# A four-layer attention and feed-forward kernel on one core: the low-rank weight made at the beginning of the third layer, another order at the beginning and at the end of the last layer, and biases added by VectorE

## The chip, the cores and the metric

One core of a Trainium2 chip runs the whole program in one launch. The metric is device microseconds (us) of one execution. Three timed runs of the kernel before gave a median of 1951.28 us (1949.75 to 1956.28). Five engines share the work: TensorE (PE; PEld is its weight load), VectorE (DVE), ScalarE (ACT), GpSimd (POOL), and SyncE (SP), which issues most DMAs. They run their own instruction streams and wait for each other through semaphores.

## The reference

The input x has 8 batches of 56 rows with 128 numbers each; the context has 8 x 1500 x 128. Four layers follow, each an attention and a feed-forward part, each with a layer norm and a residual sum:

```python
x = x + L0_xattn(norm(x), ctx, ctx, ...)       # 16 heads of 8, softmax
x = x + L0_ffn(norm(x), ...)                   # 8 gated steps over the batches
x = x + L1_xattn(norm(x), ctx, ctx, mask, ...) # 16 heads, mask
x = x + L1_ffn(norm(x), Wg, bg, W1, ...)       # 8 experts, top 2
x = x + L2_xattn(norm(x), ctx, ctx, Wq, Wk)    # only the 32 largest scores of a row count
x = x + L2_ffn(norm(x), ...)                   # shared expert and 8 experts, top 2
x = x + L3_xattn(ctx, norm(x), ...)            # 16 heads of 64, keys: context and x itself
x = x + L3_ffn(norm(x), ...)
# L3_ffn: lilora = up_aux @ (lora_up @ (lora_down @ down_aux))
#         x @ W.T + b + x @ lilora.T
```

All arithmetic is in fp32.

## The kernel before

x lies in SBUF as X, 120 partitions by 4 groups: two batches of 56 rows to a group, the second from partition 64 on. Every norm (ln_dve, ln_act, ln_pe) goes VectorE statistics, ScalarE square root, VectorE scaling, TensorE transposes into PM, ScalarE copy to XNT. ln_pe issues dummy matmuls, fill(n), on TensorE ahead of its wait.

The instruction streams of the engines are written out by hand, layer after layer, and each engine runs strictly in its written order; what an engine waits for are counted semaphores. PSUM has eight banks: PS (four), TR (two), PO and PM.

**First queries.** project_q leaves the projected queries in PS, ScalarE (q_act) copies them to QT and raises q_ready, GpSimd (build in queries, or top_queries in the third layer) multiplies QT with a head mask into QP, the operand of the scores of one batch. TensorE waits for q_ready at the end of project_q, runs fill(2) in the second layer or fill(3) in the third, and then waits for GpSimd's q_made1 or qb_ready2 ahead of the first scores. The keys are there by then.

**Expert layers.** moe_pe forms the gate logits of four groups in PO, adds the bias with a one-row matmul (ones by grow) to each, then runs experts one after another: up, GELU on ScalarE, down, and VectorE adds the result into X. In the second of them four one-row matmuls (ones by bs2) add the shared expert's bias to the experts' biases in PM.

**Fourth layer.** After two norms (the sixth on x, the seventh on its result, into XN2) TensorE makes 16 products G3 by LT, one per head, into the four banks of PS; ScalarE copies each to Q3. Then unit_pe begins: it transposes a batch's context (prepare), waits for GpSimd's copies of keys and queries (KTT, QP), computes scores in 13 chunks, and after fill(3) enters a pipeline of 16 units (a batch, 8 of 16 heads). A unit's slot turns its maxima, spreads them, weighs the values of the unit before it (weigh in three parts, with the sums of the exponentials, GpSimd's EA, after the first) and computes the scores of the unit after it. In the drain, the slot behind the last unit, stand the rest of the weighing, sums_spread, fill(4), and project, which joins 16 heads to the output; VectorE adds it to X. The reciprocal of the sums and the product with it are output in unit_dve.

SP's queue loads the next batch's context into NAT when GpSimd has copied four things for the batch before (v3_ready) and ScalarE has turned it.

**End.** TensorE turns the three low-rank factors, makes the low-rank weight by three matmuls, each waiting for ScalarE's copy of the one before, and after the eighth norm adds three matmuls for each of four groups: W, the bias row, the low-rank weight. VectorE adds the sum to X, and two DMAs write the result.

Of the kernel before, what the change touches and what calls it, by code (L numbers as in the profile page):

```python
# [12 lines left out]
ALU = mybir.AluOpType  # L13
# [158 lines left out]
def megakernel(nc, A, scratch, normal, out):  # L172
    ctx = ExitStack()
    with ctx:
# [35 lines left out]
        rows = sb("rows", [1, 5, D])  # L210
        rbv, rbo0, rbos, rbo1, rb3 = (rows[:, i, :] for i in range(5))
        grow = sb("grow", [1, 2, NEXP])
# [16 lines left out]
        bs2 = sb("bs2", [1, D])  # L229
# [116 lines left out]

        def rolled(w, n):

            at = (D - QUAD * n) % D
            return w[:, :, :].rearrange("p a d -> p (a d)")[:, at:at + D]  # L350
# [22 lines left out]
        def _(sp):  # L373
# [5 lines left out]
            sp.wait_ge(S("x_clear"), 1)  # L379
# [92 lines left out]
            sp.wait_ge(S("x_final"), 1)  # L472
            for of, to in halves(out):
                sp.dma_start(to, of).then_inc(S("out_saved"), 16)
            sp.wait_ge(S("out_saved"), 32)
# [4 lines left out]
        def _(pool):  # L480
# [52 lines left out]
            def queries(layer):  # L533
# [25 lines left out]
                build(0, 0)  # L559
                build(1, 1)  # L560
                if layer == 1:
                    pool.wait_ge(S("w_l3s"), 16 * 4)
                    pool.wait_ge(S("crs_made"), 1)
# [19 lines left out]
            load(rb3, row(A["L3_ffn_b"]), "w_col")  # L583
# [30 lines left out]
            load(grow[:, 0, :], row(A["L1_ffn_bg"]), "w_moe1")  # L614
# [6 lines left out]
            load(grow[:, 1, :], row(A["L2_ffn_gb2"]), "w_moe2")  # L621
            load(b2b[:, :], A["L2_ffn_be2"], "w_moe2")
            load(bs2[:, :], row(A["L2_ffn_bs2"]), "w_moe2")

            for dst, src, k in ((w1B, "ln1_w", 128), (b1B, "ln1_b", 128), (w2B, "ln2_w", ROWS), (b2B, "ln2_b", ROWS)):
                load(dst[:, :], A[f"L3_xattn_{src}"].partition_broadcast(k), "w_l3s")
            for dst, src in ((ld_, "lora_down"), (lu_, "lora_up"), (da_, "down_aux"), (ua_, "up_aux")):
                load(dst, A[f"L3_ffn_{src}"], "w_lora")
# [38 lines left out]
            top_queries(0, 0)  # L667
# [17 lines left out]

            pool.wait_ge(S("xn_ready"), 8)
            for a in range(2):
                of = slice(HQ * a, HQ * a + NQ)
                link(pool.tensor_tensor(LN_[:, :, :].rearrange("p (g a) d -> p a g d", a=2)[:, a, :, :], XN2[of, :, :],
                                        w2B[of, :].rearrange("p (a d) -> p a d", a=1).to_broadcast([NQ, NG, D]), ALU.mult))  # L690
            link(pool.tensor_tensor(LN_[:, :, :], LN_[:, :, :],
                                    b2B[0:NQ, :].rearrange("p (a d) -> p a d", a=1).to_broadcast([NQ, NB, D]), ALU.add))
            pool.wait_ge(S("lat_t"), 1)
            pool.wait_ge(S("q3_ready"), NH)
# [28 lines left out]
            for b in range(2):  # L723
                keys_queries(b, b)
                values(b, b)
# [14 lines left out]
        def _(pe):  # L740
# [15 lines left out]
            def rows_pe(layer, start=None):  # L756
# [46 lines left out]
                def scores(i, k):  # L803

                    g, b, j, par = 2 * TILES_B * i + k, 2 * i + k // TILES_B, k % TILES_B, (k // TILES_B) % 2
                    if j == 0:
                        stand(pe, S(f"q_made{layer}"), b + 1)
# [118 lines left out]
            def unit_pe():  # L926
# [30 lines left out]

                def maxima_turn(u, up):
# [13 lines left out]
                def weigh(u, b, up, par, p):  # L972
# [11 lines left out]
                    if p == 0:  # L984
                        sums(u, up)
# [20 lines left out]
                def project():  # L1006

                    y = TR[0:HQ + NQ, 0, 128:256]
                    for h in range(NH):
                        mm = pe.matmul(y, QB[:, h, :, :].rearrange("p a q -> p (a q)")[:, 0:HQ + NQ], M3[:, h, :],  # L1010
# [8 lines left out]
                def slot(ring, i, s):  # L1019
# [7 lines left out]
                    def part(p):  # L1027
                        if not first:
                            weigh(u - 1, bp, (s - 1) % 2, ((s - 1) // 2) % 2, p)
# [20 lines left out]
                    part(1)  # L1050
                    scores(4)
# [14 lines left out]
                    if drain:  # L1066
                        pe.wait_ge(out_made, u - 1 + 2 * PRIME)
# [1352 lines left out]
```

## Time and profile before

| | us or share |
|---|---|
| median of three timed runs | 1951.28 |
| profiled execution | 1952.64 |
| its span, first to last instruction | 1950.7 |
| TensorE busy | 1658.2 (85%) |
| VectorE busy | 1366.4 (70%) |
| ScalarE busy | 1032.9 (53%) |
| GpSimd busy | 717.0 (37%) |
| mean granted TensorE clock | 0.921 |

In a timeline, each row gives its start from the span's beginning, its length, the engine, the line of the kernel, what is written and read, and how many instructions are merged; a bracket gives the engine's idle time ahead of it and what ended that.

### The profile page before, as it was taken

The numbers are of one execution on the slowest core, as the hardware profiler recorded it, in microseconds if no ns is written. First come the engines' busy times: TensorE is split into PE (matmuls) and PEld (weight loads), VectorE is DVE, ScalarE is ACT, GpSimd is POOL, SyncE is SP. The second block draws the span as 40 slices with busy tenths as digits, with TensorE's granted clock in tenths as the row PEclk, the third lists the DMA queues.
The fourth block names the chain that finished last, engine by engine and source line by source line (L and its number), as shares of the span: only waits on it lengthen the run. The fifth ranks groups of instructions, "written<-read, shape, count | busy, mean of one in ns | idle before, by whom it ended". The sixth has DMA issues, their size and how long they took to land.

```text
span 1950.7 us, 33260 instructions
## 1 busy us (share of the span) xinstructions
PE 1658.2 (85%) x11364; PEld 965.2 (49%) x11364; DVE 1366.4 (70%) x2319; ACT 1032.9 (53%) x1529; POOL 717.0 (37%) x337
## 2 busy tenths in 40 slices
PE   5999999899999998667767776777689999999997
PEld 3666666656666665334333343333355345444444
DVE  3666666356556523999999998999922877776764
ACT  3556666466666642555545554555444655555542
POOL 3000040053352201676666766666622322222221
PEclk8999999999999988778787887888879999999998
DMA  3100123011111101101101011010000000000000
GB/s 105 49 33 32 45 92 92 17 48 73 56 63 66 51 1 52 32 5 34 38 1 37 4 33 29 9 37 4 18 1 11 22 17 16 16 16 16 0 0 5
DMA packets 20726, 62.18 MB, mean 32 GB/s; under 512 B 3423, under 2 KB 10640, under 8 KB 20628
## 3 DMA queue, kind: packets, MB, share of 16 engines
q1 hardware_dynamic: 17604, 53.50, 8.1%
q0 software_dynamic: 3024, 7.47, 1.4%
q8 instruction: 50, 0.82, 0.2%
q14 instruction: 48, 0.39, 0.1%
HBM read 48.45 MB, written 12.52 MB: 31 GB/s over the span
## 4 chain that ended last, share of the span: by engine, by line
PE 62%; issue 14%; DVE 13%; ACT 5%; POOL 2%; DMA 2%; DVEq 1%; SPq 1%; ACTq 0%; POOLq 0%
PE TR L830 9%; PE PS L955 8%; PE PS L814 7%; PE PS L1140 5%; DVE m L2173 4%; PE PO L848 4%; PE PM L982 4%; PE PO L982 4%; PE PS L781 3%; PE TR L1343 2%; PE PS L1334 2%; DVE VV L2177 2%; PE PS L776 2%; DVE ACC L2177 2%; DMA CT<-ctx_transposed 2%
## 5 line engine op out<-in xcount | busy, mean ns | idle before, releaser
L1140 PE MATMUL PS<-KTT,QP 128*128 128x500 f32 x336 | 245.4, 890 | 143.7 <-ACT ST L1686 123.7
L660 POOL TENSOR_SCALAR ST<-ST,limit 128x1500 f32<-128x1500 f32 x56 | 227.8, 4068 | 215.4 <-DVE limit L2237 215.4
L1140 PEld LDWEIGHTS PS<-KTT,QP 128*128 128x128 f32 x336 | 91.4, 287 | 267.5 <-issue 150.4
L830 PE MATMUL TR<-ident,ST 112*125 112x112 f32 x1536 | 220.8, 280 | 1.6 <-issue 0.9
L830 PEld LDWEIGHTS TR<-ident,ST 112*125 112x125 f32 x1536 | 192.6, 190 | 59.3 <-issue 57.4
L1508 ACT ACTIVATE ST<-TR 125x448 f32<-125x448 f32 x256 | 138.9, 543 | 149.2 <-PE TR L830 149.2
L2173 DVE MAX8 m<-VV 128x8 f32<-128x750 f32 x224 | 202.8, 926 | 0.0
L1499 ACT ACTIVATE ST<-ST,least_r 112x1500 f32<-112x1500 f32 x128 | 196.7, 1537 | 5.4 <-DVE least_r L1907 5.4
L1593 ACT ACTIVATE ST<-PS 125x448 f32<-125x448 f32 (+1 forms) x208 | 112.5, 543 | 156.6 <-PE PS L955 156.3
L664 POOL TENSOR_TENSOR ST<-ST 128x1500 f32<-128x1500 f32 x56 | 188.7, 3370 | 15.6 <-POOL ST L660 15.6
L536 POOL TENSOR_TENSOR QP<-ACC,hm 128x672 f32<-128x672 f32 x16 | 20.8, 1307 | 457.7 <-PE PS L814 354.6
L955 PE MATMUL PS<-QP,KTT 128*125 128x448 f32 (+1 forms) x416 | 170.3, 545 | 4.8 <-ACT ST L1593 4.3
L1907 DVE CUSTOM_DVE_ANT_1 ST<-PS,none 112x1500 f32<-112x1500 f32 x64 | 110.1, 1721 | 68.5 <-PE PS L814 67.3
L1907 DVE CUSTOM_DVE_ANT_0 ST<-PS,MM 112x1500 f32<-112x1500 f32 x64 | 110.1, 1721 | 67.8 <-PE PS L814 67.8
L718 POOL TENSOR_TENSOR mats<-ST 125x1792 f32<-125x1792 f32 x16 | 65.8, 4111 | 247.4 <-ACT ST L1598 247.4
L814 PE MATMUL PS<-KTT,QP 32*112 32x500 f32 x768 | 142.7, 630 | 3.2 <-DVE least_r L1907 2.3
L1919 DVE COPY ST<-TR 125x448 f32<-125x448 f32 x128 | 79.8, 624 | 87.4 <-PE TR L830 86.2
L1677 ACT ACTIVATE SUB<-PS 128x750 f32<-128x750 f32 x56 | 44.6, 797 | 161.1 <-PE PS L1140 161.1
L2177 DVE MATCH_REPLACE8 VV<-m,VV 128x750 f32<-128x750 f32 x140 | 128.9, 924 | 0.0
L848 PE MATMUL PO<-ST,VV 125*17 125x112 f32 x3072 | 123.5, 263 | 0.0
L1154 PEld LDWEIGHTS TR<-ident,ST 128*125 128x125 f32 x672 | 94.5, 203 | 54.1 <-issue 41.8
L1686 ACT ACTIVATE ST<-PS 128x1500 f32<-128x1500 f32 x56 | 79.5, 1420 | 78.1 <-DVE VV L2209 78.1
(343 smaller groups left out, 3077.1 us busy)
## 6 DMA issues: line engine op xcount, KB each, us to landing
NAT<-in_ctx SPq DMA_DIRECT2D x20, 750.0 KB
CT<-ctx_transposed SPq DMA_DIRECT2D x12, 750.0 KB, 10.6
ctx_transposed<-CT SPq DMA_DIRECT2D x8, 750.0 KB, 3.3
ctx_normal<-NAT SPq DMA_DIRECT2D x8, 750.0 KB
NAT<-ctx_normal SPq DMA_DIRECT2D x8, 750.0 KB
big<-in_L_ffn_W POOLq DMA_DIRECT2D x2, 2048.0 KB, 12.9
ST<-in_ctx SPq DMA_DIRECT2D x4, 750.0 KB
ST<-ctx_transposed SPq DMA_DIRECT2D x4, 750.0 KB, 4.6
```

The costliest lines, as they stand in the source:

```text
L660: pool.tensor_scalar(P[:, k % 2, :], SC[:, k % 2, :], limit[:, k % 2:k % 2 + 1], None, ALU.is_ge).then_inc(S("reached"), 1)
L664: pool.tensor_tensor(P[:, k % 2, :], P[:, k % 2, :], E[:, :], ALU.mult).then_inc(S("p_ready2"), 1)
L814: mm = pe.matmul(PS[0:PAIR, n, 0:500], QP[rows_, par, at:at + PAIR], KTT[rows_, par, n * 500:(n + 1) * 500], start=True, stop=True)
L830: mm = pe.transpose(TR[0:CK, (k + r) % 2, m * PAIR:(m + 1) * PAIR], RP[0:PAIR, k % RING, c * CK:(c + 1) * CK], ident[0:PAIR, 0:PAIR])
L848: mm = pe.matmul(PO[QUAD * m:QUAD * m + VW, 0:PAIR], VP[0:CK, par, 4 * r + m, j, :], PR[0:CK, k % 2, 4 * r + m, :], start=(r == 0), stop=( ...
L955: pe.matmul(o, KTT[:, par, c * CK:c * CK + size(c)], QP[:, par, half * UNIT:(half + 1) * UNIT], start=True, stop=True).then_inc(made, 1)
L982: mm = pe.matmul(o[:, 0:UNIT], V3[0:size(c), par, c, :], SU[0:size(c), up, c, :], start=(c == 0), stop=(c == chunks - 1))
L1140: mm = pe.matmul(PS[:, n, 0:500], QP[:, par, 128 * j:128 * j + 128], KTT[:, par, n * 500:(n + 1) * 500], start=True, stop=True)
L1499: act.activation(RP[0:PAIR, k % RING, :], RP[0:PAIR, k % RING, :], ACT.Exp, scale=-1.0, bias=least_r[:, k % RING:k % RING + 1]).then_inc(S ...
L1907: dve.tensor_tensor_reduce(out=RP[0:PAIR, k % RING, :].rearrange("p (n x) -> p n x", n=ROLLS), in0=PS[0:PAIR, 0:ROLLS, 0:500], in1=mask, s ...
L2173: return mark(dve.max(into[:, 8 * r:8 * r + 8], of))
L2177: return mark(dve.match_replace(out=of, in_to_replace=found[:, 8 * r:8 * r + 8], in_values=of, imm_value=LOWEST))
```

## The change

Six edits, in the order of the program:

- The first batch's query operand of the second and third layers is built by VectorE straight from PSUM; ScalarE copies the queries only after that (semaphore q_first). GpSimd builds the second batch as before.
- In the third layer low_rank replaces fill(3) on TensorE, with VectorE's copies between its matmuls. Its last step adds W, so that one weight holds both.
- Logit biases, the shared expert's bias and the last bias come as broadcast rows (growB, bs2B, b3B) and are added by VectorE; the one-row matmuls go.
- In the fourth layer the context's transposes stand ahead of the sixth norm; eleven of the 16 queries come before the first scores, five after them; GpSimd copies the first batch's queries in two halves.
- In the drain the sums and their spread move ahead, inside the last weighing; project runs in two halves with a wait each, into the other bank of TR; fill(4) goes.
- At the end four matmuls remain, two per bank; VectorE adds in two halves, with two DMAs after each.

```diff
             def queries(layer):   # GpSimd; likewise for the third layer
-                build(0, 0)
+                if layer == 0:
+                    build(0, 0)
+                else:
+                    pool.wait_ge(S("q_first"), 1)
+                    pool.sem_inc(S("q_made1"), 1)
                 build(1, 1)
...
             def q_act(layer):
                 act.wait_ge(S("q_ps"), layer + 1)
+                if layer:
+                    act.wait_ge(S("q_first"), layer)
...
             ln_dve(2, X, XN)
+            dve.wait_ge(S("q_ps"), 2)
+            dve.tensor_tensor(QP[:, 0, 0:ROLLS * 4 * NQ].rearrange("p (n a q) -> p n a q", n=ROLLS, q=NQ),
+                              PS[:, 0:ROLLS, 0:NQ].rearrange("p n (a q) -> p n a q", a=1)
+                              .to_broadcast([D, ROLLS, 4, NQ]),
+                              hm4[:, :].rearrange("p (n a q) -> p n a q", n=1, q=1).to_broadcast([D, ROLLS, 4, NQ]),
+                              ALU.mult).then_inc(S("q_first"), 1)
             dve.wait_ge(S("q_ready"), 2)
...
             ln_pe(4, XN, 3)
             project_q(2)
-            fill(3)
+            low_rank()
             top_pe()
...
+            dve.wait_ge(S("lora_ps"), 4)
+            dve.tensor_tensor(lwT, TR[:, 1, 256:384], tw["L3_ffn_W"], ALU.add).then_inc(S("lora_ready"), 1)
...
-                        pe.matmul(o, rows_of(XNT, g), wg1[:, :], start=True, stop=False)
-                    mm = pe.matmul(o, ones[0:1, 0:ROWS], grow[:, which, :], start=False, stop=True)
+                        mm = pe.matmul(o, rows_of(XNT, g), wg1[:, :], start=True, stop=True)
...
-                link(dve.tensor_copy(lg[:, :, :], PO[0:ROWS, 0:NG * NEXP].rearrange("p (g e) -> p g e", e=NEXP)))
+                link(dve.tensor_tensor(lg[:, :, :], PO[0:ROWS, 0:NG * NEXP].rearrange("p (g e) -> p g e", e=NEXP),
+                                       growB[:, which:which + 1, :].to_broadcast([ROWS, NG, NEXP]), ALU.add))
...
+                    if e == 5 and which:
+                        link(dve.tensor_tensor(X[:, :, :], X[:, :, :], bs2B[:, :].rearrange("p (a d) -> p a d", a=1)
+                                               .to_broadcast([ROWS, NG, D]), ALU.add))
...
+                def query(h):
+
+                    o = query_bank(h)
+                    if h >= 4:
+                        pe.wait_ge(S("q3_ready"), h - 3 if h < PAIRS + 2 else h - 2)
+                    pe.matmul(o[:, 0:T], G3[:, h, :], LT[:, :], start=True, stop=True).then_inc(S("q3_ps"), 1)
...
                 prepare(ring, 0)
-                first_scores_wait(ring.k, 0)
+                ln_pe(6, XN, 1)
+                ln_pe(7, XN2, 2)
+                pe.wait_ge(S("lat_t"), 1)
+                for h in range(PAIRS):
+                    query(h)
+                for h in range(PAIRS, PAIRS + 3):
+                    query(h)
+                pe.wait_ge(used, ring.k)
+                pe.wait_ge(S("v3_ready"), 1 + PRIME)
+                pe.wait_ge(S("qb_ready2"), NB + 1)
                 for c in range(chunks):
                     score(ring, c, 0, 0)
-                fill(3)
+                for h in range(PAIRS + 3, NH):
+                    query(h)
...
                         maxima_turn(u, s % 2)
+                        if first:
+                            pe.wait_ge(S("v3_ready"), 2 + PRIME)
                         scores(0)
...
+            pool.tensor_copy(KTT[:, 0, NK:NK3], LT[:, 0:NQ]).then_inc(S("v3_ready"), 1)
+            for half, sem in ((0, "qb_ready2"), (1, "v3_ready")):
+                of = slice(PAIRS * half, PAIRS * (half + 1))
+                pool.wait_ge(S("q3_ready"), PAIRS * (half + 1))
+                pool.tensor_copy(QP[:, 0, :].rearrange("p (h q) -> p h q", q=NQ)[:, of, :], Q3[:, of, 0:NQ])\
+                    .then_inc(S(sem), 1)
+            values(0, 0)
+            keys_queries(1, 1)
+            values(1, 1)
...
                     part(1)
+                    if drain:
+                        sums(u - 1, (s - 1) % 2)
+
+                        def spread():
+                            pe.wait_ge(out_made, u - 1 + 2 * PRIME)
+                            sums_spread(u - 1)
+
+                        part(2, spread)
+                        project(1, True)
+                        return
...
-                    if drain:
-                        pe.wait_ge(out_made, u - 1 + 2 * PRIME)
-                        sums_spread(u - 1)
-                        fill(4)
-                        pe.wait_ge(out_made, u + 2 * PRIME)
-                        project()
...
+            ln_pe(8, XN, 2)
             pe.wait_ge(S("lora_ready"), 6)
-            ln_pe(8, XN, 2)
             for g in range(NG):
-                o = PS[0:ROWS, 0, g * D:(g + 1) * D]
-                x_ = XNT[:, 128 * g:128 * g + ROWS]
-                pe.matmul(o, x_, tw["L3_ffn_W"], start=True, stop=False)
-                pe.matmul(o, ones[0:1, 0:ROWS], rb3, start=False, stop=False)
-                mm = pe.matmul(o, x_, lwT, start=False, stop=True)
-            mm.then_inc(S("y_last"), 1)
+                mm = pe.matmul(PS[0:ROWS, g // 2, g % 2 * D:g % 2 * D + D], XNT[:, 128 * g:128 * g + ROWS], lwT,
+                               start=True, stop=True)
+                if g % 2:
+                    mm.then_inc(S("y_last"), 1)
...
+            for h in range(2):
+                dve.wait_ge(S("y_last"), h + 1)
+                of = slice(2 * h, 2 * h + 2)
+                dve.tensor_tensor(X[:, of, :], X[:, of, :], PS[0:ROWS, h, 0:2 * D].rearrange("p (g d) -> p g d", d=D),
+                                  ALU.add).then_inc(S("x_final"), 1)
```

## Rows read from the trace of the kernel before

**Rows 1.** Busy time in windows, one batch: us, each engine's busy us, PEclk, DMA

```profile
936.00:1018.00 82.00, 58.23 (x352) 32.02 (x351) 77.26 (x136) 42.63 (x59) 55.58 (x17) 0.83 0.08 23
```

**Rows 2.** Timeline, second layer's first queries: start us, us, engine, line, operation

```profile
393.17 1.42 ACT L1451 ACTIVATE ACC<-PS 128x448 f32<-128x448 f32 x3 [2.61 <-PE PS L1266]
...
394.63 1.77 PE L745 MATMUL PS<-ones,ident 128*128 128x448 f32 x4 [1.50 <-ACT ACC L1451]
...
396.37 1.10 PE L814 MATMUL PS<-KTT,QP 32*112 32x500 f32 x6
```

**Rows 3.** Timeline, fourth layer's beginning: VectorE, GpSimd and the SP queue

```profile
1506.57 0.28 SPq L469 DMA_DIRECT2D NAT<-ctx_normal  x1
...
1513.97 1.09 DVE L2043 TENSOR_TENSOR ACC<-ACC,ST 125x896 f32<-125x896 f32 x1 [0.41 <-ACT ST L1593]
...
1514.61 1.78 POOL L711 COPY VV<-NAT 125x1536 f32<-125x1536 f32 x1 [7.12 <-DMA NAT<-ctx_normal]
...
1515.47 1.86 DVE L2043 TENSOR_TENSOR ACC<-ACC,ST 125x896 f32<-125x896 f32 x1 [0.41 <-ACT ST L1593]
```

**Rows 4.** Timeline, expert layers: one-row matmuls and the one behind them

```profile
696.01 0.37 PE L1363 MATMUL PO<-grow,ones 1*120 1x8 f32 x2
...
1465.25 0.38 PE L1383 MATMUL PM<-bs,ones 1*120 1x128 f32 x2
...
1465.47 0.38 PE L1381 MATMUL PM<-b2b,GT 8*120 8x128 f32 x2
```

**Rows 5.** Timeline, third layer's beginning: fills and first scores

```profile
763.21 4.85 PE L745 MATMUL TR<-ones,ident 128*128 128x448 f32 x6 [0.63 <-ACT ACC L1451]
...
767.84 3.40 PE L1140 MATMUL PS<-KTT,QP 128*128 128x500 f32 x6
```

**Rows 6.** Windows in those fills: busy us, then PEclk

```profile
765.00:768.00 3.00, 3.00 (x6) 1.36 (x5) 0.00 (x0) 0.00 (x0) 1.95 (x2) 0.50 0.78 221
```

**Rows 7.** Timeline, low-rank chain: its first and its last matmul

```profile
1933.27 0.21 PE L1410 MATMUL TR<-ident,lo 4*100 4x4 f32 x1 [0.46 <-DVE X L2090]
...
1935.86 0.48 PE L1418 MATMUL TR<-lot 50*128 50x128 f32 x2 [0.36 <-ACT lot L1845]
```

**Rows 8.** Timeline, fourth layer's beginning on TensorE

```profile
1490.44 12.27 PE L1404 MATMUL PS<-LT,big 128*128 128x448 f32 x32 [0.91 <-ACTq L1833]
...
1505.57 10.17 PE L955 MATMUL PS<-QP,KTT 128*125 128x448 f32 x26 [0.58 <-ACT KTT L1587]
...
1515.68 2.53 PE L745 MATMUL TR<-ones,ident 128*128 128x448 f32 x6
...
1520.83 1.02 PE L969 MATMUL TR<-DG,ones 112*125 112x448 f32 x2
```

**Rows 9.** Timeline, the drain

```profile
1913.04 0.52 ACT L1616 ACTIVATE SUB<-PS 128x448 f32<-128x448 f32 x1
...
1914.67 0.93 PE L996 MATMUL PS<-mats,ones 125*1 125x448 f32 x8 [2.78 <-POOL mats L721]
...
1924.19 1.02 PE L1003 MATMUL TR<-SUB,pick 128*128 128x448 f32 x2
...
1929.06 3.75 PE L1010 MATMUL TR<-big,QB 128*120 128x128 f32 x32 [0.83 <-DVE QB L2083]
```

**Rows 10.** Timeline, table loads of the square root, and the end

```profile
1479.10 1.28 ACT L1434 ACT_TABLE_LOAD   x1
...
1934.16 0.38 DVE L1867 BATCH_NORM_AGGREGATE mv<-st 120x2 f32<-120x6 f32 x4
...
1936.67 1.28 ACT L1434 ACT_TABLE_LOAD   x1
...
1941.19 0.48 PE L1424 MATMUL PS<-mats,XNT 128*120 128x128 f32 x2 [0.66 <-ACT XNT L1444]
...
1946.35 0.78 PE L1426 MATMUL PS<-lot,XNT 128*120 128x128 f32 x2
...
1947.88 0.82 SPq L474 DMA_DIRECT2D out<-X  x2
```

More of the change, by code:

```diff
@@ L209, in megakernel @@
         colat = {n: col[:, i:i + 1] for i, n in enumerate(COLS)}
-        rows = sb("rows", [1, 5, D])
-        rbv, rbo0, rbos, rbo1, rb3 = (rows[:, i, :] for i in range(5))
-        grow = sb("grow", [1, 2, NEXP])
+        rows = sb("rows", [1, 4, D])
+        rbv, rbo0, rbos, rbo1 = (rows[:, i, :] for i in range(4))
+        b3B = sb("b3B", [ROWS, D])
+        growB = sb("growB", [ROWS, 2, NEXP])
+        bs2B = sb("bs2B", [ROWS, D])
         TW = mats[:, 12 * D:23 * D].rearrange("p (n d) -> p n d", d=D)
@@ L470, in _ @@
                   .then_inc(S("nat_in3"), 16)
[L472 to L475, printed above, removed]
+            for h in range(2):
+                sp.wait_ge(S("x_final"), h + 1)
+                for of, to in halves(out):
+                    sp.dma_start(to[:, 2 * h:2 * h + 2, :], of[:, 2 * h:2 * h + 2, :]).then_inc(S("out_saved"), 16)
+            sp.wait_ge(S("out_saved"), 64)
             sp.wait_ge(S("ct_saved"), 16 * NB + 16)
@@ L613, in _ @@
             load(wg1[:, :], A["L1_ffn_Wg"], "w_moe1")
-            load(grow[:, 0, :], row(A["L1_ffn_bg"]), "w_moe1")
+            load(growB[:, 0, :], A["L1_ffn_bg"].partition_broadcast(ROWS), "w_moe1")
             load(b2a[:, :], A["L1_ffn_b2"], "w_moe1")
@@ L666, in _ @@
             pool.wait_ge(S("q_ready"), 3)
[L667 removed]
+            pool.wait_ge(S("q_first"), 2)
+            pool.sem_inc(S("qb_ready2"), 1)
             top_queries(0, 1)
@@ L806, in scores @@
                     if j == 0:
-                        stand(pe, S(f"q_made{layer}"), b + 1)
+                        if layer == 1 and isinstance(b, int) and b == 0:
+                            pe.wait_ge(S("q_first"), 1)
+                        else:
+                            stand(pe, S(f"q_made{layer}"), b + 1)
                         stand(pe, out_of, items.keys_done(b))
@@ L983, in weigh @@
                                        start=(c == 0), stop=(c == chunks - 1))
-                    if p == 0:
+                        if between and c == 4 * p + 2:
+                            between()
+                    if p == 0 and not (isinstance(u, int) and u == UNITS - 1):
                         sums(u, up)
@@ L1004, in sums_spread, with project @@
                       .then_inc(S("sums_spread3"), 1)
-                def project():
-                    y = TR[0:HQ + NQ, 0, 128:256]
+                def project(bank=0, halves=False):
+                    y = TR[0:HQ + NQ, bank, 128:256]
                     for h in range(NH):
+                        if halves and h % PAIRS == 0:
+                            pe.wait_ge(out_made, UNITS - 1 + h // PAIRS + 2 * PRIME)
                         mm = pe.matmul(y, QB[:, h, :, :].rearrange("p a q -> p (a q)")[:, 0:HQ + NQ], M3[:, h, :],
@@ L1133, in scores @@
                     if j == 0:
-                        pe.wait_ge(S("qb_ready2"), b + 1)
+                        if isinstance(b, int) and b == 0:
+                            pe.wait_ge(S("q_first"), 2)
+                            pe.wait_ge(S("q_ready"), 3)
+                        else:
+                            pe.wait_ge(S("qb_ready2"), b + 1)
                         pe.wait_ge(S("k_ready2"), 3 * b + 3)
@@ L1380, in moe_pe @@
                             o = PM[0:ROWS, g * D:(g + 1) * D]
-                            mm = pe.matmul(o, GT[:, g * ROWS:(g + 1) * ROWS], b2[:, :], start=True, stop=not which)
-                            if which:
-                                mm = pe.matmul(o, ones[0:1, 0:ROWS], bs2[:, :], start=False, stop=True)
+                            mm = pe.matmul(o, GT[:, g * ROWS:(g + 1) * ROWS], b2[:, :], start=True, stop=True)
                         mm.then_inc(S("bias_ps"), 1)
@@ L2075, in shift, with output @@
                     ins.then_inc(S("shifted3"), 1)
-                def output(cnt, u, pair, half, up):
+                def output(cnt, u, pair, half, up, whole=False):
                     o = (PO, PM)[up][:, 0:UNIT]
```

150 lines of the change are left out of this document (74 added, 76 removed).

## The prediction

> **What bounds the kernel now.** I read the page first: busy shares, the 40 slices, the chain that ended last. TensorE is busy 85% of the span, but the slices show several regimes, so I took the timeline of each place that the change touches, then the granted clock in windows. The reader is to see that nearly every touched place is a short serial stretch with one engine working at a time, where what is removed counts in full; only the expert layers are bound by TensorE outright. The long stretches between them are hardly touched: one batch of the third layer's attention takes 82 us, of which VectorE is busy 77.26 and TensorE 58.23 at a mean granted clock of 0.83 [rows 1]. They should move as blocks, and their length counts only in a rival.
>
> The sum is made on the profiled execution: 1952.64 us, span 1950.7. The median of the runs is 1951.28, 1.36 less; I take the same difference off at the end. Plus means longer.
>
> **Second layer's first queries: +0.9.** Before, ScalarE copies three slices of queries out of PSUM (1.42 us), TensorE sees q_ready and runs fill(2) for 1.77, while GpSimd builds the first batch under that cover; scores follow at 396.37 without a gap [rows 2]. After, VectorE builds it from PSUM first and ScalarE waits for q_first before copying. But project_q still makes TensorE wait for q_ready, and fill(2) still stands behind it. So GpSimd's work, which the fills hid, goes, and VectorE's work in front of q_ready appears. The trace has no such VectorE operation; the nearest takes 1.09 us for 896 elements a partition [rows 3], so 672 take about 0.82, with 0.08 for two hand-overs: +0.9. Ends: +0.3 (a third of that, as no row shows this form) and +1.1 (the time of 896).
>
> **First expert layer: -1.2.** Four one-row matmuls (grow) leave the logits. Each pair of passes lasts 0.37 [rows 4]; overlap makes it cost less, 0.22 at least by the spacing of the same kind in the second expert layer [rows 4]. I take 0.30: four save 1.2 (0.9 to 1.5). Everything up to the first expert starts from these logits. VectorE's copy of the logits becomes an addition of the same size: 0.
>
> **Third layer's beginning: +2.0.** Before, queries leave ScalarE at 763.16; fill(3) runs 4.85 us and ends the wait; GpSimd's build is covered. Scores start at 767.84 and take 3.40 [rows 5]. After: q_ps stood at 762.6 (763.16 less a copy of 0.5, a third of the 1.42 in [rows 2], and a hand-over); VectorE's build of 896, 1.09, to 763.75; ScalarE's copy, 0.5, to 764.3; then low_rank instead of the fills. The same chain at the kernel's end takes 3.07, from 1933.27 to 1936.34, ScalarE's copies between its matmuls included [rows 7]; VectorE's copies of the same tiles I take as equal. It ends at 767.4, or at 768.6 if its matmuls run at half clock; I take 768.1, +0.3. The clock comes on top: the fills ran at a granted 0.50 [rows 6] and only then did TensorE reach the full level, during the scores. Low_rank is sparse, so I expect all six score passes at the low level: 4.85/6 for 448 columns is 0.90 for 500, 5.4 for six; part may recover, so 5.1, +1.7. Ends: -1.0 (chain 3.07, six passes at the 0.42 per 448 columns of [rows 8], 2.8) and +3.8 (768.6, 5.4, second scores 1.0 longer). What hides the low-rank addition on VectorE is the first scores.
>
> **Second expert layer: -2.1.** The same four grow matmuls, -1.2, and four bs2 matmuls of 0.22 by their spacing, -0.9, where TensorE goes from one expert to the next without a stop [rows 4]. VectorE's added pass over 512 elements, some 0.6 by the 1.09 for 896, fits between two experts; uncovered it costs that. Ends: -1.2 and -2.4.
>
> **Fourth layer's beginning: -4.2.** Before: 16 queries of 0.767 from 1490.44, then a stop until the copies and the turned context are out, scores 1505.57 to 1515.74, fill(3) to 1518.21, and 2.62 later the spread of the first maxima at 1520.83 [rows 8]. After, the context's transposes stand in front of the sixth norm; the last waits for a bank that ScalarE frees behind the square root, which I put at +0.4 (0 to 0.8). Eleven queries then end at 1499.3; the first half's copy by GpSimd needs query 8, at 1497, and is done by then. Scores to 1509.4, five queries to 1513.3, under which VectorE ends its maxima. The spread would come 2.62 later, but unit 1's scores stand ahead of it and wait for the last query's copies: ScalarE 0.5, GpSimd about 0.5 for half the queries, then two scores of 0.8. That gives 1516.2: -4.6. On GpSimd the first copy of values moves behind the queries' second half, so SP's second context load, issued at 1506.57 and landed by 1514.6 [rows 3], goes out near 1516.5 and lands near 1524.5. GpSimd's first exponentials wait for it; their sums are read after 1534, so I charge nothing.
>
> [rows 3] also show an addition on VectorE of 1.86 beside a GpSimd copy, where its like takes 1.09. After the change a GpSimd copy of that sort falls on the diagonal that the spread needs: 0 to 0.8; I take 0.4, so -4.2. The Trainium skill, SBUF — State Buffer, "Who interferes with whom", says that a VectorE instruction with both inputs in SBUF and a GpSimd instruction that reads SBUF exclude one another, the later one waiting in full. By that rule the charge is 0.8 and the sum 0.4 less gain; the trace agrees for one pair, but issue order decides. Ends of this part: -5.0 and -0.8 (eight passes at half clock, 0.43 more each, and the 0.8).
>
> **End: -11.3.** Drain: TensorE waited for GpSimd's sums until 1914.67; now for ScalarE's copy, done 1913.56 [rows 9], so the same 10.5 us of work (1914.67 to 1925.2) ends at 1924.1. In it the last spread stands ahead of two chunks and ends at 1922.6. From spread to projection took 3.85 (reciprocal and product): 1926.45. The projection's first half runs from 1924.1, the second, 1.87, to 1928.3, against 1932.81 [rows 9]: -4.5. The removed fill(4) stood beside the reciprocal: 0. Then the variance was ready at 1934.54, but ScalarE sat in the low-rank chain and began its table load at 1936.67, 1.28 long [rows 10]. Without that chain the load starts when ScalarE's last work ends, as at 1479.10, where it ran ahead of its wait: -2.1 and -1.3. From its end to the final matmuls, 3.24, stays. Twelve final matmuls, 5.94, become four; one lasts 0.78 at the half clock of the end, some 0.07 of it under the next, so 2.8, as the stretch before them is thin: -3.1. The last addition halves: -0.3. The bias addition on VectorE, 0.6, lies beside the transposes. From issue to the span's end 2.82 stays. Ends: -9.2 (load uncovered 1.3, two more issues 0.8) and -12.7 (finals at full clock, -1.2 more).
>
> Nothing for the beginning (one row load less on a GpSimd queue that is done before the first queries; x waits for the same memset) and for broadcast loads, issued a whole layer early.
>
> **Sum:** 0.9 - 1.2 + 2.0 - 2.1 - 4.2 - 11.3 = -15.9: 1936.7 on the profiled execution, 1935.4 as a median.
>
> **Rivals.** A, cold queries: the fills that kept TensorE busy ahead of the fourth layer's norms give way to a few transposes with a stop between, and queries start at the low level. For: 763.21 shows fills at half speed after a thin stretch [rows 5, 6]. Against: the queries of before ran at 0.383 a pass, full level, with long stops ahead too [rows 8]. Eight passes at 0.81: +3.4, 1938.8. The Trainium skill, TensorE: Matmul & The Clock Gate, Part 1, calls the half rate the default that sustained activity lifts; that is this rival, and the trace agrees for layer three and not for layer four.
>
> B, the clock stays high: final matmuls and the first top-k scores at the full level, -1.2 and -3.0: 1931.2. For: the chain [rows 7] itself ran at full speed behind the projection. Against: the fills of [rows 5, 6].
>
> C, slower than before: the third layer starts in another phase against the clock, and its score bursts, always behind pauses, stay low. TensorE's 58.23 at 0.83 is 48.3 of full-clock work a batch; it becomes the bound below a granted 48.3/82 = 0.59, and eats the gain at 0.575 (2 us on each of eight batches). At 0.55 a batch takes 87.9, +47 in all: 1982. For: the clock there moves. Against: it would have to stay low in every batch, and 0.83 stands far off.
>
> **Numbers.** Forecast 0.62, A 0.16, B 0.12, C 0.04, several bad ends together 0.06 (1942 or more, a part of it no change). The bounds added up run from -22.3 to -7.2 with all ends alike, which is unlikely; taking A, B and most of the bounds, the range is 1930.5 to 1941.5. What this kernel's measurement can tell is 0.3%, 5.9 us: faster 0.92, same 0.04, slower 0.04.
>
> **What would show it.** Layer two's first scores about 0.9 later after q_ps, behind fills that start later; the top-k scores behind low_rank, six passes near 0.85; no one-row matmuls on the logits; the first scores of layer four some 6 us earlier, but a stop before unit 1's scores; a projection in two halves; the square root's table load before the variance; four final matmuls. The forecast is wrong if the queries run at the low level, if the table load still waits, or if a batch of layer three is not 82 us.

## The result: 1921.22 us, and twice the gain that was forecast

The changed kernel takes 1921.22 us (median of four, 1918.28 to 1924.66) against 1951.85 for the kernel before: a ratio of 0.9842, 95% interval 0.9825 to 0.9859. The forecast was 1935.4, range 1930.5 to 1941.5. The sign was right; the gain is 30.6 us instead of 15.9, beyond the range.

The profiled execution took 1924.66, with a span of 1922.9 (before: 1950.7). To find where 27.8 us went I set the same VectorE instructions of both traces beside one another. What lies between two of them is a stage:

| from, to (start in before, in after) | before | after | measured | forecast |
|---|---|---|---|---|
| start to the third norm's statistics (689.55, 690.73) | 689.55 | 690.73 | +1.2 | +0.9 |
| to the fourth norm's (756.74, 752.86): first expert layer | 67.19 | 62.13 | -5.1 | -1.2 |
| to the first tile's limit (787.06, 786.38): third layer's beginning | 30.32 | 33.52 | +3.2 | +2.0 |
| to the last tile's limit (1416.33, 1406.14): 56 tiles | 629.27 | 619.76 | -9.5 | 0 |
| to the sixth norm's statistics (1482.84, 1470.47): second expert layer | 66.51 | 64.33 | -2.2 | -2.1 |
| to the first reciprocal of the sums (1571.58, 1556.76): fourth layer's beginning | 88.74 | 86.29 | -2.5 | -4.2 |
| to the end: drain, low-rank end, output | 379.12 | 366.14 | -13.0 | -11.3 |

Three rows carry the error: the tiles, which were to move as blocks, the first expert layer and the end. In the rows below a matmul shows as two passes, so that four matmuls are x8. The trace of after, timeline of VectorE where its third-layer loop returns for the first time (start, length, engine, line, operation; in the bracket the idle time ahead of it and what ended that):

```profile
1011.54 0.92 DVE L2211 MAX8 m<-VV 128x8 f32<-128x750 f32 x1
1013.58 0.09 DVE L2215 MATCH_VALUE_LOAD ACC<-m,ACC 128x8 f32 x1 [1.12 <-issue]
```

The same place in the trace of before:

```profile
1014.93 0.92 DVE L2173 MAX8 m<-VV 128x8 f32<-128x750 f32 x1
1019.31 0.09 DVE L2177 MATCH_VALUE_LOAD ACC<-m,ACC 128x8 f32 x1 [3.46 <-issue]
```

VectorE stands 3.46 us with nothing that the profile could name as the cause ("issue"); in after it stands 1.12. At the second return it is 3.33 and 1.11. The other idle times of this kind on VectorE, ScalarE and TensorE are 0.32 us or less in both traces. Between the last MAX8's start and the end of the stall the DMA view counts, on the instruction queue, two packets in before, one in after:

```profile
q14 instruction: 2, 0.02, 1.3%
```

```profile
q14 instruction: 1, 0.01, 1.1%
```

The first expert layer in after, timeline of TensorE:

```profile
696.33 1.00 PE L1423 MATMUL PO<-wg,XNT 128*120 128x8 f32 x8 [0.73 <-ACT XNT L1481]
697.19 6.61 PE L1395 MATMUL PS<-XNT,big 128*128 128x448 f32 x16
703.64 3.66 PE L1404 MATMUL TR<-big,ST 128*120 128x128 f32 x32
```

The same in before, the end of the logits (their one-row half is [rows 4]) and the first sixteen passes:

```profile
695.70 0.38 PE L1362 MATMUL PO<-wg,XNT 128*120 128x8 f32 x2 [0.72 <-ACT XNT L1444]
...
698.46 9.23 PE L1334 MATMUL PS<-XNT,big 128*128 128x448 f32 x16
```

The logits go from 2.76 us (695.70 to 698.46) to 0.86 (696.33 to 697.19). That is 1.9 less, not 1.2, since the eight passes that are left follow one another at 0.11 us, where the sixteen of before took 0.17 each. The sixteen passes behind them go from 9.23 to 6.61. Windows in those passes, before and after (busy times of PE, PEld, DVE, ACT and POOL, then the granted clock, DMA share, GB/s):

```profile
698.50:704.00 5.50, 5.50 (x9) 2.63 (x9) 2.95 (x23) 3.42 (x5) 0.00 (x0) 0.50 0.00 0
```

```profile
697.20:703.00 5.80, 5.72 (x17) 2.76 (x17) 2.94 (x23) 5.05 (x9) 0.00 (x0) 1.00 0.01 3
```

The end of after, timeline, against [rows 9, 10]:

```profile
1905.17 1.28 ACT L1471 ACT_TABLE_LOAD   x1
...
1911.59 2.01 PE L1039 MATMUL TR<-big,QB 128*120 128x128 f32 x16 [0.21 <-DVE QB L2121]
...
1915.36 0.30 ACT L1471 ACTIVATE std<-mv,epst 120x4 f32<-120x4 f32 x1 [8.91 <-DVE mv L1903]
...
1918.37 1.13 PE L1461 MATMUL PS<-lot,XNT 128*120 128x128 f32 x8 [0.66 <-ACT XNT L1481]
...
1919.62 1.68 SPq L480 DMA_DIRECT2D out<-X  x4
```

The table load ends before the variance, the projection's second half takes 2.01, and eight final passes take 1.13 in all, where twelve matmuls took 5.94.

### The profile page after: what moved, and what is told of

Read it like the earlier page. It is cut to its first block, busy times and chain, and to the rows that moved or that the text cites. A ratio compares the mean times of both kernels' runs of the same rounds, so it can differ in the third digit from the quotient of the medians.

```text
span 1922.9 us, 33144 instructions
## 1 busy us (share of the span) xinstructions
PE 1633.7 (85%) x11300; PEld 951.0 (49%) x11300; DVE 1372.3 (71%) x2330; ACT 1030.3 (54%) x1523; POOL 714.0 (37%) x336
## 4 chain that ended last, share of the span: by engine, by line
PE 61%; issue 15%; DVE 14%; ACT 5%; DMA 2%; DVEq 1%; POOL 1%; SPq 1%; ACTq 0%; POOLq 0%
PE TR L848 9%; PE PS L973 8%; PE PS L832 7%; PE PS L1188 5%; DVE m L2211 5%; PE PO L866 4%; PE PM L1007 4%; PE PO L1007 4%; PE PS L796 3%; DVE VV L2215 2%; PE TR L1404 2%; PE PS L791 2%; DVE ACC L2215 2%; DMA CT<-ctx_transposed 2%; PE PS L1395 2%
## 5 line engine op out<-in xcount | busy, mean ns | idle before, releaser
L1792 ACT ACTIVATE ST<-TR 125x512 f32<-125x512 f32 x168 | 94.3, 597 | 47.9 <-PE TR L1202 47.6
```

## Experiments

Each run is compared with the kernel before on the same chip (whose median there was 1953.2 to 1954.9) and, by medians, with the changed kernel's 1921.2. Beside the changed kernel itself the kernel before took 1951.85, which is 1.4 to 3.0 us less, so a difference of some 3 us from the changed kernel's median tells nothing. Nor do the traces' totals: the first layer's attention, which no run edits, differs among them by up to 5.7 us (the next norm's statistics start at 350.98 in run 2 and at 356.68 in run 10). Small effects are therefore read from the stages of the traces.

**1 and 2. The place of the loop.** Added on VectorE, in front of the first four experts' additions (n is 3 in the kernel before and 31 in the changed one, where the expectations say two and thirty; in the traces the loop's first return then comes 8 and 120 instructions later in VectorE's stream, as expected):

```
+ if which == 0 and e < 4:
+     for _ in range(n):
+         dve.sem_inc(S("turns"), 1)
```

> The kernel before with eight semaphore increments added on VectorE, two in front of each of the first four experts' additions of the first expert layer, so that its third-layer loop stands eight instructions later in its stream, as far as the change moved it; nothing else is changed. Theory P (place): in the trace of before VectorE stands 3.46 and 3.33 us at the loop's two returns with no wait that the profile shows, in the trace of after 1.12 and 1.11; this hangs on where the loop stands in the code. Then the two stalls fall to about 1.1 here too, two batches take about 161.6 us instead of 163.9, and the run is 4.5 to 4.7 us faster than before: ratio 0.9977. Rival W (work): the stalls were shortened by what the change does ahead of the loop (biases, low-rank weight, queries in two portions). Then they stay at 3.3 to 3.5 and the time stays within 0.5 us of before.

Measured: 1947.12, ratio 0.9969 (0.9958 to 0.9981). Eight instructions that compute nothing made the kernel some 6 us faster. The rows of the two returns in this run:

```profile
1014.59 0.09 DVE L2177 MATCH_VALUE_LOAD ACC<-m,ACC 128x8 f32 x1 [1.14 <-issue]
...
1175.23 0.09 DVE L2177 MATCH_VALUE_LOAD ACC<-m,ACC 128x8 f32 x1 [1.36 <-issue]
```

Measured: 1929.59, ratio 0.9880 (0.9852 to 0.9908), 8.4 us above the changed kernel. The stalls are back:

```profile
1010.96 0.09 DVE L2215 MATCH_VALUE_LOAD ACC<-m,ACC 128x8 f32 x1 [3.39 <-issue]
...
1174.77 0.09 DVE L2215 MATCH_VALUE_LOAD ACC<-m,ACC 128x8 f32 x1 [3.35 <-issue]
```

Theory P holds and W falls: the place of the loop decides, with none of the change's work undone, and 128 instructions further than in before the length of before is back. No other distance was tried. On the page of before the instruction queue moved 0.39 MB in 48 packets, 8 KB each. The Trainium skill, Runtime: NRT & Kernel Launch, "Instruction fetch mechanics", counts 256 instructions to 16 KiB; by that ratio, an estimate, 8 KB hold the 128 by which the loop of run 2 stands behind that of before. In the trace of run 2 the 56 tiles take 626.63 us, 6.9 more than in after: 4.5 at the returns and 2.3 at other tiles. No other stage behind the first layer differs by more than 0.2. The rest of the 8.4 between the medians was not followed.

**3 and 4. The loop written out.** `with dve.Fori(0, NB // 2 - 1) as i:` became `for i in range(NB // 2 - 1):`, on VectorE alone.

> The kernel before with VectorE's third-layer loop of three turns written out, the same instructions in the same order with constants for what was worked out from the turn; the other engines keep their loops. Theory P: no return, so no stall: 3.46 + 3.33 = 6.8 us faster than before, ratio 0.9965. If the stalls only hide a wait that would come up anyway (tiles 21 and 35 held by scores or by GpSimd), less than 2 us faster.

> The changed kernel with the same loop written out. Theory P: the two stalls of 1.1 us go: 2.2 us faster than the changed kernel, about 1919 if that one is at 1921.2; ratio to before 0.983. Rival: no difference, as the scores of the next tile come no earlier.

Measured: 1942.30, ratio 0.9942 (0.9925 to 0.9958), and 1919.62, ratio 0.9825 (0.9808 to 0.9841). Neither trace has such a stall left. The first gained 10.9 by medians where 6.8 were expected; in its trace the tiles are 13.2 us shorter, 6.8 of it the two stalls. The second gained 1.6 by medians where 2.2 were expected, but not for the expected reason alone: in its trace the tiles are 8.3 us shorter than in after, 2.2 of it the stalls, and the second layer, which was not edited, took 4.2 back (run 9).

**5. The logits' bias alone,** in the kernel before:

```
- pe.matmul(o, rows_of(XNT, g), wg1[:, :], start=True, stop=False)
- mm = pe.matmul(o, ones[0:1, 0:ROWS], grow[:, which, :], start=False, stop=True)
+ mm = pe.matmul(o, rows_of(XNT, g), wg1[:, :], start=True, stop=True)
```

(the second layer's likewise), the bias is loaded as a broadcast row, and VectorE's copy of the logits became the addition.

> The kernel before, with the bias of the expert logits added by VectorE in both expert layers and nothing else. Theory K: the eight one-row passes (and the waits between accumulating passes) stretch the logits from 0.86 to 2.76 us, and behind this thin stretch the granted clock falls to 0.50 in the first passes of the first expert layer (before: 9.23 us for sixteen passes, after: 6.61). Then, from the third norm's first statistics to the first expert's addition, 5.0 us go in the first expert layer (the logits in about 1.0 us, sixteen passes in 6.6 at a clock of 1.00), and 1.3 in the second; with the loop's stalls as in before (3.3 to 3.5 us) the run is 6 to 7 us faster: ratio 0.9967. Rival, the prediction's sum: 1.2 us in each layer, 2.4 in all, ratio 0.9988.

Measured: 1952.86, ratio 0.9993 (0.9984 to 1.0003). The place itself did what theory K says:

```profile
694.23 1.00 PE L1362 MATMUL PO<-wg,XNT 128*120 128x8 f32 x8 [0.73 <-ACT XNT L1443]
695.09 6.61 PE L1334 MATMUL PS<-XNT,big 128*128 128x448 f32 x16
```

From the third to the fourth norm the stage takes 4.7 us less than in before, and the second expert layer 1.3 less. In every trace with the one-row matmuls the stage from the third to the fourth norm takes 67.0 to 67.3 us, and in every one without them, and without the low-rank chain in it, 61.9 to 62.5. Yet the run as a whole is only 2.0 us faster by medians, where 6 to 7 were expected, and its interval holds no change. By its trace, 1.1 went back at the third layer's first tile, 3.7 in the fourth layer and 2.0 at the end, none of which was edited.

**6 and 7. Is that how a shift acts?** Sixteen or forty-eight increments on VectorE between `top_dve()` and `ln_dve(5, X, XN)`, in the kernel before.

> The kernel before with sixteen semaphore increments on VectorE between the third layer and the fifth norm, where VectorE works alone: a pure delay, read from the trace as the gap in front of that norm. Theory S (shift): what follows moves as a block, and the run gets longer by the delay, within 0.5 us. Theory G (granted clock): the stages behind it meet the clock's changes at other moments, as the fourth layer did in three variants of before that came earlier by 6 to 12 us and took 3.7 us longer there; then the length from the second expert layer to the end changes by more than 1 us.

> The same with forty-eight increments. Theory S: three times the delay of the other run, and nothing else. Theory G: the stages behind change by some other amount than there, so that the two runs' times don't differ by the delays' difference.

Measured: 1954.09, ratio 0.9992 (0.9983 to 1.0002), and 1961.44, ratio 1.0028 (1.0017 to 1.0039). The traces show delays of 1.5 and 4.5 us at the norm. The first vanished, and not by the clock: three fills at the low level (4.85 us) end last there, and VectorE's norm lies under them. The second cost 6.6 in the medians (3.3 to 7.6 by the interval, so that the time alone does not exclude the delay's own 4.5). Its profiled execution, the longest of its ten, loses 1.1 at the second expert layer, 3.7 in the fourth layer and 2.0 at the end on top of the delay. One row shows the kind, the four passes of fill(2) ahead of the fourth layer's queries, 1.78 long in before and in the run with sixteen:

```profile
1492.92 3.22 PE L745 MATMUL TR<-ones,ident 128*128 128x448 f32 x4 [0.66 <-ACT XNT L1444]
```

Theory S falls for that execution: shifted stages did not keep their length. The same 3.7 us were lost in the fourth layer in runs 1, 3 and 5, which came to it 6 to 12 us earlier. Whether other executions of before lose them too is not known, as one was profiled.

**8. The values' copies.** GpSimd's order at the fourth layer's beginning in the changed kernel:

```
  keys of batch 0
  queries of batch 0, first half
+ values(0); values of batch 1
  queries of batch 0, second half
- values(0, 0); keys_queries(1, 1); values(1, 1)
+ pool.wait_ge(S("max_spread3"), 1)
+ keys and queries of batch 1
```

> The changed kernel with GpSimd's copies of the first two batches' values put between the two portions of the fourth layer's first queries, where GpSimd waits 15.6 us, and the copies of the second batch's keys and queries put behind the spread of the first maxima; the second context load goes out some 16 us earlier. Theory D: VectorE's diagonal took 2.14 us instead of 0.62 because GpSimd copied values beside it (1.46 us, both in SBUF). Then the diagonal takes 0.62 again, the spread starts 1.5 us earlier after the last query, and the run is 1.5 us faster than the changed kernel, up to 2.6 if the additions on VectorE 12 us later (10.09 instead of 8.99) become free of GpSimd too. Rival: the spread waits for something else, as unit 1's scores: 0.

Measured: 1920.71, ratio 0.9830 (0.9812 to 0.9847): 0.5 below the changed kernel by medians, which can't be told from nothing. The place changed as expected. In after:

```profile
1503.01 2.14 DVE L2090 TENSOR_TENSOR DG<-ident,rmx 112x448 f32<-112x448 f32 x1
...
1503.21 1.46 POOL L712 COPY VV<-NAT 125x1536 f32<-125x1536 f32 x1
```

In this run:

```profile
1494.34 1.47 POOL L744 COPY VV<-NAT 125x1536 f32<-125x1536 f32 x1 [8.26 <-DMA NAT<-ctx_normal]
...
1500.30 0.62 DVE L2098 TENSOR_TENSOR DG<-ident,rmx 112x448 f32<-112x448 f32 x1
```

But the spread comes only 0.5 earlier behind the maxima (2.39 us after the reduction, at 1501.98, for 2.90 in after, at 1505.20), since the second unit's first scores fill TensorE until then: the rival was half right. The additions took 9.00, as theory D has it, though they did not become free of GpSimd: its sums lie beside them here as in before (8.99). What left them is the copy of the second batch's values. That copy now falls on an addition of the first unit:

```profile
1494.89 1.86 DVE L2087 TENSOR_TENSOR ACC<-ACC,ST 125x896 f32<-125x896 f32 x1 [0.41 <-ACT ST L1640]
```

The stretch from the sixth norm to the eighth is 2.3 us shorter than in after; runs 9 and 11 are 1.7 shorter there without this edit, which leaves some 0.6 for it. And the second layer is 4.2 longer (next run).

**9. The first queries by GpSimd again,** in the second and third layers of the changed kernel (both VectorE instructions taken out, `build(0, 0)` and `top_queries(0, 0)` back).

> The changed kernel with the second and third layers' first queries built by GpSimd as before, the low-rank chain left where the change put it. By the prediction's sum: the second layer's first scores come 0.9 us earlier after its queries (fill covers GpSimd again); in the third layer VectorE's 1.09 us leaves the path and GpSimd's 1.7 lies beside the chain of 4.0: 1.1 earlier. Together 2 us faster than the changed kernel. Rival: the second layer gives it back further on (its loop is bound by VectorE), so only 1.1.

Measured: 1920.04, ratio 0.9823 (0.9807 to 0.9840), 1.2 below the changed kernel. The second layer shows why the price of VectorE's portion is no constant. TensorE stops 1.50 us ahead of fill(2) here and in before, 2.46 with the portion. In after the clock survives that stop; in run 8 it doesn't:

```profile
393.90 2.29 PE L768 MATMUL PS<-ones,ident 128*128 128x448 f32 x4 [2.46 <-ACT ACC L1498]
396.12 2.02 PE L840 MATMUL PS<-KTT,QP 32*112 32x500 f32 x6
```

(1.78 and 1.10 in after). From the second norm to the third, after and run 2 lose 1.1 us against before, run 10 2.9, runs 4, 8 and 11 5.2 to 5.3 each, all with VectorE's portion; this one loses 0.7, and no other trace without the portion more than 0.9. In the third layer the 1.18 in front of the chain were gained (TensorE's wait is 0.64 instead of 1.82), and 0.84 of it was lost to a query projection at the low level.

**10 and 11. The low-rank chain between the first experts,** with TR's regions moved to PM:

```
  ln_pe(4, XN, 3)
  project_q(2)
- low_rank()
  top_pe()
...
  down(e - 1)
+ if which == 0: low_rank(e - 1)
```

Run 11 begins it one expert earlier, and has `fill(3)` between the projection and the wait for q_ready.

> The changed kernel with the low-rank chain cut into four steps between the first experts of the first expert layer, in a bank that is free there; the third layer's scores follow its queries with nothing between. Theory C (chain): the 4.0 us from TensorE's first transpose of the chain at 760.47 to the scores at 764.51 stand on the path, less the 1.0 that the queries' copy needs: the first tile's limit comes 2.5 to 3.5 us earlier after the fourth norm; the scores' six passes stay near 5 us (a low clock). The expert layer takes 0 to 0.8 us longer. In all 2 to 3.5 us faster than the changed kernel. Rival: the first keys or the queries' copies end last there: under 1 us.

Measured: 1926.98, ratio 0.9849 (0.9824 to 0.9874): 5.8 above the changed kernel by medians, but the ratio's interval holds that of the changed kernel (0.9825 to 0.9859), so that slower is not shown; the expected 2 to 3.5 us did not come. The chain did leave the path: from the fourth norm to the first scores 7.91 us instead of 11.65. But TensorE now waited 1.22 for VectorE's last addition of the chain ahead of an expert's bias, and the expert layer, from the third norm to the fourth, took 5.5 longer:

```profile
733.72 1.10 PE L1448 MATMUL PM<-b2a,GT 8*120 8x128 f32 x8 [1.22 <-DVE lot L2399]
734.75 4.97 PE L1399 MATMUL PS<-XNT,big 128*128 128x448 f32 x8
```

Eight passes take 3.17 elsewhere in that layer. And the first scores ran at the low level:

```profile
768.99 4.98 PE L1188 MATMUL PS<-KTT,QP 128*128 128x500 f32 x6 [2.02 <-ACT ACC L1496]
```

> The changed kernel with the low-rank chain in four steps between the first experts of the first expert layer, begun one expert earlier than in the run before it so that TensorE does not wait for it, and fill(3) back behind the third layer's query projection, in front of the wait for the queries. Theory C+K (chain and clock): the fills again bring the granted clock up ahead of the first scores; six passes take 3.4 us again instead of 5.0 to 5.3, and the first tile's limit comes 3.2 us earlier after the fourth norm than in the changed kernel, as in the kernel before (30.3 us instead of 33.6); the first expert layer stays as short as in the changed kernel (53 us from its first addition's layer statistics on, no pass at half clock). Rival C (chain alone): only 0.6 us earlier.

Measured: 1920.10, ratio 0.9822 (0.9805 to 0.9838). TensorE no longer waits for the chain (the expert layer costs 1.5 more than in after), and the fills lie under the wait for the queries:

```profile
761.99 3.06 PE L760 MATMUL TR<-ones,ident 128*128 128x448 f32 x6
764.89 2.67 PE L1188 MATMUL PS<-KTT,QP 128*128 128x500 f32 x6
```

The first tile's limit comes 28.6 us behind the fourth norm, 4.9 earlier than in after (33.5): both the chain and the clock count, as theory C+K has it. The second layer took 4.2 back.

**12. Together:** runs 4, 8 and 11 with one fill instead of three, and GpSimd's first queries in the second layer only.

> All that paid so far, on the changed kernel: VectorE's third-layer loop written out (-2.2), the values copied between the two portions of the fourth layer's queries (-2.3), the second layer's first queries by GpSimd again (-0.3 to -4), the low-rank chain between the first experts (-3.7 at the third layer's beginning) with one fill of two passes in the wait for the queries. Sum -8.5 to -12: 1909 to 1913. If the scores of the third layer's first tiles stay at the low clock (5 us for six passes), -6: 1915.

Measured: 1912.78 (1912.27 to 1913.08), ratio 0.9780 (0.9763 to 0.9796): 8.4 us faster than the changed kernel by medians, with an interval that lies clear of the changed kernel's, and within the expected 1909 to 1913. Its trace gains 6.6 at the third layer's beginning and 4.7 in the tiles and loses 2.2 in the first expert layer.

## Why the prediction missed, step by step

**The step that failed: the long stretches "should move as blocks".** The 56 tiles lost 9.5 us. Of this, (3.46 - 1.12) + (3.33 - 1.11) = 4.6 are the loop's two returns, which depend on where the loop stands in VectorE's code (runs 1 and 2); the change put eight instructions ahead of it. The Trainium skill, Runtime: NRT & Kernel Launch, "Instruction fetch mechanics", says that a taken branch to code outside the window held on the engine waits for a fetch of it. The trace agrees: a packet of the instruction queue goes out at each return, in before a second one inside the stall, and in run 3, where the loop is written out, none at this place (1011.18 to 1014.01). VectorE's shorter loops, with 240, 163 and 132 instructions a turn in the trace, return without such a stall; this one has 627.

The other 4.9 lie at other tiles. Run 2 has the whole change but the loop's place, and its tiles take 6.9 of the 9.5 back: the returns, and 2.3 more at tiles behind them. So most of the loss goes with the loop's place. About 2.2 does not: it stands at the 6th and the 9th to 11th tile (counted from the first limit), ahead of the first return, in after and in run 2 alike. In before VectorE waits there for scores, 1.29 us at the 9th tile. The burst of six score passes one tile ahead took 5.07 us; in after it took 2.75, and the wait is gone:

```profile
860.19 5.07 PE L1140 MATMUL PS<-KTT,QP 128*128 128x500 f32 x6 [4.42 <-ACT ST L1686]
...
878.77 0.94 DVE L2205 TENSOR_TENSOR VV<-PS,SUB 128x750 f32<-128x750 f32 x1 [1.29 <-ACT SUB L1677]
```

```profile
859.35 2.75 PE L1188 MATMUL PS<-KTT,QP 128*128 128x500 f32 x6 [1.61 <-ACT ST L1744]
```

My rival C judged TensorE by its mean over a batch [rows 1] and let it reach the path below 0.59. At these tiles, where the keys are folded, one burst of six passes reaches it by itself. Apart from the returns, the tiles of runs 1 and 3, which changed only the loop's place or form, differ from before by 3.5 and 6.4 us; those of run 5, and of runs 6 and 7, which differ only behind the tiles, by 0.1 or less. What sets the clock of one burst was not settled.

**First expert layer, -1.2: mis-sized, it measured -5.1.** The logits alone lost 1.9, and the passes behind them 2.6 through the clock (run 5 shows both with nothing else changed in that stage). I had counted instructions and no clock.

**Second layer's first queries, +0.9:** +1.0 at the first scores in the profiled execution (397.40 against 396.37), and up to 5.3 from the second norm to the third where the clock fell behind the longer stop (run 9).

**Third layer's beginning, +2.0: +3.2.** The order was as described: VectorE's copy 1.09, the chain from 760.47 to 764.51, six passes of 5.17 (5.1 forecast). The chain took 4.04 for the 3.8 forecast. What I had put at the upper bound only, the second scores, took 5.34 for 4.45.

**Second expert layer, -2.1:** -2.2.

**Fourth layer's beginning, -4.2: -2.5.** The context's transposes and a fill ahead of the sixth norm's were priced at 0.4, at most 0.8. Queries start 8.99 us behind that norm's statistics (1470.47 to 1479.46) instead of 7.60: 1.4. The fill ran at the low level, and the norm's transposes behind it:

```profile
1473.20 1.71 PE L760 MATMUL PS<-ones,ident 128*128 128x448 f32 x2
...
1474.70 1.01 PE L767 MATMUL PM<-ident,XN 120*128 120x120 f32 x4
```

The diagonal took 2.14 for 0.62, which is 1.5 more where I had 0.8 as the most, but most of that lay beside scores and the spread waited 0.35 for it, about the 0.4 that I took. Then the second unit's additions took 10.09 for 8.99, on which I had charged nothing. GpSimd's sums lie beside them in before too, and stretch them there (8.99 for four that take 1.09 each alone). What is new is the copy of the second batch's values, which came late with the context load and fell on the first addition:

```profile
1513.18 1.82 POOL L712 COPY VV<-NAT 125x1536 f32<-125x1536 f32 x1 [6.83 <-DMA NAT<-ctx_normal]
...
1513.80 2.14 DVE L2079 TENSOR_TENSOR ACC<-ACC,ST 125x896 f32<-125x896 f32 x1
```

From the additions to the next maxima 0.8 of it stayed (13.24 for 12.44). -4.2 + 1.0 + 0.8 = -2.4. The Trainium skill, SBUF — State Buffer, "Who interferes with whom", calls the port that both engines share an exclusive lock. The trace agrees for both pairs: run 8 moves the copies, and both lengths return. I had looked at one of the two.

**End, -11.3: -13.0.** The drain gained 4.4 for 4.5, the square root 3.4 for 3.4. The finals took 1.13 instead of the 2.8 forecast: four of them at a clock of 1.00, where the twelve of before fell half way, to 0.52 from 1943.30 on. That is the first half of rival B.

**The rivals.** A did not come: the queries ran at 0.39 a pass. B's second half did not: the top-k scores stayed low. C's place was right and its sign was wrong. Two of the bounds were added up wrongly: the fourth layer's upper one is -4.6 + 3.4 + 0.8 = -0.4 and the end's lower one -11.3 - 1.2 = -12.5; the forecast does not rest on them. The profiled pair differs by 28.0 and the medians by 30.6, as the profiled execution of after was the longest of its four.

## What to carry to other kernels

Before a change is priced by counting instructions, look for TensorE's thin stretches and stops ahead of its bursts: one-row matmuls and stops cost more behind them than in them (here 1.9 us in the logits and 2.6 behind them), and what is gained can be lost at a later place that was not edited (run 5). Look for idle time ended by "issue" where a long loop returns: it depends on the place in the code and can go by writing the loop out. Judge an engine by its single bursts where the other waits, not by its mean.

## What was not expected of the hardware

Eight instructions that compute nothing made a kernel 6 us faster. A loop's return on VectorE cost 3.3 to 3.5 us at one place and 1.1 to 1.4 eight instructions further. An addition on VectorE took 1.86 to 2.14 us beside a GpSimd copy and 1.09 alone. A stop of TensorE of 1.22 us was followed by eight passes in 4.97 instead of 3.17.
